# A paired attention whose TensorE takes its units in fours instead of twos

## The edit

TensorE's loop steps by four units: scores of four, then, where one is due, the values of a pair, then the transposes of the four units of the group before. ScalarE makes the two copies of a group ahead of its third and its fourth exponential; VectorE makes its two in a row after the fourth row maximum and the third reciprocal, and behind them the copy of Z.

```diff
-PAIR_BANKS, PAIR_LAG, PAIR_VALUES_LAG = 4, 4, 12
+PAIR_BANKS, PAIR_STEP, PAIR_VALUES_LAG, PAIR_Z_LAG = 4, 4, 12, 16
...
-    for i in range(0, U + PAIR_VALUES_LAG, 2):
-        for u in (i, i + 1):
+    for i in range(0, U + PAIR_VALUES_LAG, PAIR_STEP):
+        for u in range(i, i + PAIR_STEP):
             if u < U:
                 scores(u)
-        for u in (i - PAIR_LAG, i - PAIR_LAG + 1):
+        if i >= PAIR_VALUES_LAG and (i - PAIR_VALUES_LAG) % (2 * QT) == 0:
+            values((i - PAIR_VALUES_LAG) // (2 * QT))
+        for u in range(i - PAIR_STEP, i):
             if 0 <= u < U:
                 transposes(u)
-        if i >= PAIR_VALUES_LAG and (i - PAIR_VALUES_LAG) % (2 * QT) == 0:
-            values((i - PAIR_VALUES_LAG) // (2 * QT))
...
-    for i in range(U + PAIR_LAG):
-        v = i - PAIR_LAG
-        if v >= 0 and v % 2 == 0:
-            pair_copy(nc, act, A, b, v)
+    for i in range(U + PAIR_STEP):
+        if i >= PAIR_STEP and i % PAIR_STEP >= 2:
+            pair_copy(nc, act, A, b, i // PAIR_STEP * PAIR_STEP - PAIR_STEP + i % PAIR_STEP // 3 * 2)
         if i < U:
             exps(i)
...
-    for i in range(U + PAIR_VALUES_LAG + 2):
+    for i in range(U + PAIR_Z_LAG - 2 * QT):
...
-        v = i - PAIR_LAG
-        if 0 <= v < U and v % 2 == 1:
-            pair_copy(nc, dve, A, b, v)
-        v = i - PAIR_VALUES_LAG - 2
+        if PAIR_STEP <= i < U + PAIR_STEP and i % PAIR_STEP == PAIR_STEP - 1:
+            for v in (i - 6, i - 4):
+                pair_copy(nc, dve, A, b, v)
+        v = i + 1 - PAIR_Z_LAG
         if v >= 0 and v % (2 * QT) == 0:
             copy_z(v // (2 * QT))
```

## The program it belongs to

```python
# stage 0
scores = jnp.einsum('bqgre,bkge->bgrqk', q, k) / jnp.sqrt(jnp.float32(D_HEAD))
causal_mask = jnp.triu(jnp.ones((seq, seq), bool), k=1)
scores = jnp.where(causal_mask, jnp.float32(-1000000.0), scores)
probs = jax.nn.softmax(scores, axis=-1)
z = jnp.einsum('bgrqk,bkge->bqgre', probs, v)
...
out = jnp.einsum('bshe,ehd->bsd', z, W_out) + b_out
# stage 1
sim = jnp.einsum('bihd,bjhd->bhij', q, k) * SCALE
attn = jax.nn.softmax(sim, axis=-1)
out = jnp.einsum('bhij,bjhd->bihd', attn, v).reshape(b, n, HEADS * DIM_HEAD)
return out @ Wout + bout
```

## The kernel as it stood

| what | value |
|---|---|
| median time of 3 runs | 4712.79 us (4709.93 to 4718.97) |
| profiled execution: its own time, its span | 4734.27 us, 4732.4 us |
| span of stage 0, of stage 1 up to 1460 us | 0 to about 955 us; from there on |
| TensorE busy in 0 to 955 us, in 955 to 1460 us | 862.80 us, 450.73 us |
| ScalarE busy in the same | 380.81 us, 197.87 us |
| VectorE busy in the same | 442.35 us, 245.85 us |
| TensorE idle ahead of transposes for GpSimd, 0 to 1500 us | 58.9 us |
| TensorE idle ahead of values for copies, 0 to 1500 us | 14.3 us ScalarE, 13.9 us VectorE |
| VectorE: row maximum of 512, copy of 512 (mean of one) | 682 ns, 691 ns |
| granted TensorE clock, 1250 to 1420 us | 1.00 |

### One profiled run, no edit

One profiled execution on the slowest core, in us unless ns is written; L12 is line 12 of the kernel. 1 busy time (PEld: TensorE's weight loads), 2 busy tenths in 40 slices (PEclk: granted clock), 3 DMA queues, 4 the chain that ended last, 5 costly groups with the idle time before them and its releaser, 6 DMA issues. The chain is left out here.

```text
span 4732.4 us, 72067 instructions
## 1 busy us (share of the span) xinstructions
PE 4178.9 (88%) x20364; PEld 2507.6 (53%) x20364; DVE 2389.4 (50%) x6374; ACT 1766.8 (37%) x4341; POOL 1207.3 (26%) x2195
## 2 busy tenths in 40 slices
PE   8999999998899987878877999997799999699998
PEld 4555555554444445656654555554333333487877
DVE  4444444554554555545554565564476665334343
ACT  4333334443443441111113665664255555211111
POOL 2222223332232333323323565554000000000000
PEclk9999999999999997888888897997699998899999
DMA  1000000001000100000001010001544342000000
GB/s 62 14 14 14 14 5 9 14 10 61 28 22 17 33 9 32 14 27 13 13 22 39 25 33 23 28 28 29 162 108 122 98 106 56 30 18 22 18 22 14
DMA packets 132763, 168.68 MB, mean 36 GB/s; under 512 B 20852, under 2 KB 95348, under 8 KB 131700
## 3 DMA queue, kind: packets, MB, share of 16 engines
q1 hardware_dynamic: 132600, 166.92, 12.2%
HBM read 114.91 MB, written 51.38 MB: 35 GB/s over the span
## 5 line engine op out<-in xcount | busy, mean ns | idle before, releaser
L344 POOL TENSOR_SCALAR arena<-arena 128x512 f32<-128x512 f32 (+3 forms) x800 | 467.2, 586 | 1306.5 <-DVE arena L457 1241.2
L436 ACT ACTIVATE arena<-bank,arena 128x512 f32<-128x512 f32 (+3 forms) x768 | 440.5, 579 | 307.3 <-DVE arena L453 303.7
L453 DVE TENSOR_REDUCE arena<-bank 128x1 f32<-128x512 f32 (+3 forms) x768 | 415.9, 547 | 214.4 <-PE bank L379 133.3
L1310 DVE TENSOR_REDUCE arena<-bank 128x1 f32<-128x512 f32 x512 | 340.1, 688 | 214.5 <-PE bank L1083 209.1
L389 PE MATMUL bank<-consts,arena 128*128 128x128 f32 x2304 | 367.1, 286 | 79.5 <-POOL arena L344 74.2
L227 POOL TENSOR_TENSOR small<-small,consts 128x4 f32<-128x4 f32 x48 | 48.8, 1018 | 1449.6 <-DVE small L207 1438.0
L1237 ACT ACTIVATE arena<-bank 128x512 f32<-128x512 f32 x512 | 296.1, 597 | 293.7 <-PE bank L1094 279.9
L375 PE MATMUL bank<-arena 64*128 64x512 f32 (+3 forms) x1536 | 392.2, 535 | 9.6 <-ACT arena L436 7.6
L389 PEld LDWEIGHTS bank<-consts,arena 128*128 128x128 f32 x2304 | 245.1, 141 | 228.6 <-issue 121.9
L1499 PE MATMUL bank<-experts_parts 128*128 128x512 f32 x1440 | 350.8, 394 | 15.0 <-DVE experts_parts L1621 14.4
L156 ACT ACTIVATE arena<-bank 128x512 f32<-128x512 f32 (+1 forms) x152 | 90.8, 597 | 721.7 <-PE bank L126 319.2
(11 more groups left out here) (259 smaller groups left out, 7413.5 us busy)
## 6 DMA issues: line engine op xcount, KB each, us to landing
tokens_after<-result SPq DMA_DIRECT2D x40, 512.0 KB, 3.2
tokens<-tokens_after SPq DMA_DIRECT2D x40, 512.0 KB, 4.1
residual<-tokens_after SPq DMA_DIRECT2D x40, 512.0 KB, 3.9
l1x_q_rows<-arena_parts SPq DMA_DIRECT2D x24, 512.0 KB, 3.8
l1x_k_rows<-arena_parts SPq DMA_DIRECT2D x24, 512.0 KB, 3.8
arena_parts<-l1x_q_rows SPq DMA_DIRECT2D x64, 192.0 KB, 4.5
arena_parts<-l1x_k_rows SPq DMA_DIRECT2D x64, 192.0 KB, 5.0
arena<-l1a_inverse_rows SPq DMA_DIRECT2D x128, 64.0 KB, 2.0
```

What stands on the lines that cost most here:

```text
L344: nc.gpsimd.tensor_scalar(pr, pr, A.rinv[:, u:u + 1], 1.0, ALU.mult, ALU.mult).then_inc(A.probs_ready, 1)
L436: nc.scalar.activation(A.probs[:, u % P_SLOTS, 0:nk], A.S[u % PAIR_BANKS][:, 0:nk], ACT.Exp, bias=A.negmax[:, u:u + 1], accum_out=A.sums[: ...
L453: nc.vector.tensor_reduce(A.negmax[:, u:u + 1], A.S[u % PAIR_BANKS][:, 0:nk], AX, ALU.max, negate=True).then_inc(A.negmax_ready, 1)
L1310: nc.vector.tensor_reduce(negmax[g % 2][:, qt, column:column + 1], S[turn_of(n)], AX, ALU.max, negate=True).then_inc(max_done, 1)
```

## Timing with the edit

The edit cost 1.0% of the run time.

The kernel got slower: 4764.04 us median of 6 runs (4748.0 to 4776.95) against 4713.93 us (4708.15 to 4718.97), a ratio of 1.0105 with a 95% interval of 1.008 to 1.013, so about 50 us. The profiled execution took 4776.95 us with a span of 4775.2 us.

What follows compares the result with a forecast made beforehand. TensorE was taken to bound both stages, with a chain through ScalarE added by the change. Stage 1's +58 us and stage 0's -6 us summed to about +52 us, giving 4764 us, range 4700 to 4815 us.

Steps and rivals of the forecast that it cites:

- The chain of the prediction: After the first transposes, ScalarE's copy, exponential, copy, exponential, about 3.0 us, precede the next fourth scores; TensorE has 2.5 us.
- its two copies and that of Z: VectorE's three copies, about 0.7 us each, delay the next row maxima, so ScalarE's copy and the fourth transposes come late.
- Stage 1: A pair goes from 12.1 us to 13.5 to 14.4 us, some 1.8 us more; over 32 pairs +58 us.
- Stage 0: Smaller operations nearly fit: about 10.3 us a pair against 10.4, over 64 pairs -6 us.
- The switches: TensorE's changes between scores and transposes are halved; at 0.15 to 0.2 us each, about 0.7 us a pair is saved.
- The other side: ScalarE keeps up; saved switches and stage 0 waits give 1 us on 96 pairs, 4617 us at best; faster 0.22.

## Review

### Why the prediction was right, and where it was right by luck

The direction and the number were right, 4764 us predicted and 4764.04 measured, and so was the engine, a chain of work through ScalarE. The number came out by luck: the terms that it was added up from were not right.

**The main cause.** Taking units in fours leaves the ring of five probability slots too short; the slots are the buffers that hold the exponentials of a unit until TensorE has transposed them. ScalarE may do one exponential of a new group of four; its second must wait until TensorE has transposed the first unit of the old group, and in every second group of stage 1 that comes only after four scores and a values product of 3.65 us. ScalarE stood idle for 3.79 us there and then had three exponentials and two copies, 3.09 us, ahead of the next group's fourth scores. With eight slots in place of five, and no other change, it had two exponentials done, the chain was 2.42 us, and the kernel took 4674.7 us: it went from 1.0105 to 0.9918 of the kernel before. The same eight slots in the kernel in twos gave 0.9993, so the cost belongs to the fours and the short ring together. A kernel with eight slots in which a copy, standing earlier in ScalarE's list, did the blocking instead had its chain of 3.10 us and its stage 0 step of 10.05 us back.

**What the ring does not explain.** In stage 1 alone the eight slots took back 0.65 of the 1.70 us that the step had grown by; 1.05 us stayed, and the stage was still 12.7 us longer than before. The traces put this into the group without a values product, where the fourth transposes still waited 0.82 us for ScalarE's copy, and into the scores, of which four took 2.29 us from start to next start with eight slots, and twice two 2.12 us in the kernel in twos. No run took these two away, so this part is read from traces and not shown by an experiment.

**The chain of the prediction.** It said that copy, exponential, copy, exponential, about 3.0 us, stand between the first transposes and the fourth scores. The chain is there and 3.09 us long, but it holds a third exponential: I took the first two as done ahead and overlooked the ring. The four operations that I had added up from their single lengths took only 2.42 us where they stood alone, in the kernel with eight slots, because each starts before the one ahead of it has ended; so the length was right by two errors against each other. The chain of the changed kernel reaches TensorE first at the fourth transposes, by gaps of 0.54 and 0.83 us in a pair, since their bank waits for the first copy. When that copy was put one place earlier in ScalarE's list, the gaps all but went and the four scores took 3.03 us instead of 2.36, with the step unchanged at 13.79 us.

**VectorE.** The prediction let its two copies and that of Z hold up the next row maxima, so that ScalarE's copy comes late and the fourth transposes wait. The trace of the changed kernel has this in the group without a values product: a wait of 1.48 us of ScalarE for a row maximum, and behind it the gap of 0.83 us. That VectorE's copies make the gap is argued, not shown. Moving the copy of Z one place later left the stage 1 step at 13.76 us, but there it delayed the second row maximum instead of the first, so it was not off the path; and no run took the two other copies apart.

**Stage 1, mis-sized.** The step of 13.5 to 14.4 us held (13.77). Multiplying its 1.8 us by 32 pairs did not: an item has four values products and one ordinary step between them. The three steps went from 13.61, 12.08 and 10.35 us to 13.77, 13.77 and 10.98, the stretch from one item's last values product to the next item's first from 51.03 to 52.29, the item from 87.06 to 90.80 us, and the stage took 30.2 us more, not 58.

**Stage 0, mis-sized.** The baseline of 10.4 us was the mean of two steps, one of which, 10.89 us, comes once an item; the ordinary step was 9.92 us. The two waited 1.20 and 0.37 us, 0.8 us on average and not over 1 us as I had it. It became 10.13 us, with waits of 0.89 us, since the ring is too short here as well: with eight slots it was 9.18 us. The stage took 3.8 us more, not 6 less, but this difference cannot be told from the clock. Items of stage 0 in the changed kernel took 130.32 us where the granted clock was 0.99 and 133.00 to 133.10 us where it was 0.96; and with the copy of Z one place later, at the same step of 10.13 us, most items had 0.99 and the stage took 1077.4 us, 6.3 less than before.

**The switches.** I had put each change between scores and transposes at 0.15 to 0.2 us, 0.7 us a pair, naming no row for it, and no run shows that price. In stage 1, with no wait between, the transposes of four units took 1.93 to 2.01 us from start to next start, those of twice two units about 2.05, so little was saved. In stage 0 with eight slots, where the waits are nearly gone, the step of 9.18 us is about 0.4 us below the 9.92 of before less its wait of 0.37 us: by this estimate a little over half of what I had put down.

**What made the sum come out.** The sum was +58 us for stage 1 and -6 us for stage 0. The two stages account for 34.0 us in the traces. Another 8.8 us are later stages with unchanged code, which varied over 41 us among the traces. That the median moved by 50 us is not explained beyond this; the part over 34 us stays open.

**The other side.** The prediction named a way to a faster kernel: ScalarE keeps up, the switches and stage 0's waits are saved, 1 us on each of 96 pairs, 4617 us at best and 4680 us at half of that (half is in fact 4665). The 4674.7 us of eight slots lie near it, but came otherwise: stage 0 fell by 58.2 us against the kernel before, and stage 1 rose by 12.7 us.

### What to carry to other kernels

When the distance between producer and consumer grows, go through every ring between them: one that cost nothing at the old distance (0.9993 with three more slots) can decide the sign at the new one (0.9918 against 1.0105). Count what an engine that works in order can finish before its first wait on the group behind; moving an operation within its list only moves the gap, unless that count grows. The Trainium skill, "Perfetto Trace Analysis", section "Optimization Strategy", says that the same gap repeating can mean too few buffers; the trace agrees, as the gap of 0.54 us in the ordinary stage 1 step went with eight slots, though the profile named a copy as its releaser.

### What the runs showed of the hardware

ScalarE did not pass a waiting instruction: with eight slots and the copy second in its list it stood for 3.80 us while its next exponential had a free slot and its row maximum. The Trainium skill, "PSUM — Partial Sum Buffer", section "Engine vs sequencer instructions", calls the queues of ScalarE, VectorE and GpSimd strict FIFO; the trace agrees with it for ScalarE.

TensorE's granted clock is not a property of a stage's code alone. With fours in stage 0 alone, stage 1 had the code of before and the same three steps, yet six of its items were granted 0.98 (a mean of stretches at 2.4 and at 1.2 GHz) where the kernel before had 1.00, and an item took 88.76 us instead of 87.06. Two successive items of stage 0 in the changed kernel took 130.32 us at 0.99 and 133.00 us at 0.96. What set it off was not tried.
